# Expert choice in four partition groups, split combination products, 52 instead of 50 scans, and a second convolution on TensorE

**Trace summary.** How to read it: one execution, slowest core, us unless ns; L and a number is a source line. 1 busy time by engine, 2 the same in 40 slices (tenths; PEclk the granted TensorE clock), 3 DMA queues, 4 the chain that set the end, 5 groups by cost and what they waited for, 6 DMA issues and landing times.

```text
span 852.6 us, 15847 instructions
## 1 busy us (share of the span) xinstructions
PE 770.8 (90%) x6391; PEld 679.6 (80%) x6391; DVE 478.3 (56%) x957; ACT 373.5 (44%) x844; POOL 323.0 (38%) x280
## 2 busy tenths in 40 slices
PE   6889886986999999999998999999999999999457
PEld 4666655764789999999996577699999999997345
DVE  0363559979385333333245966475565757554875
ACT  0131228834047566666532279644544454423120
POOL 0530010799054444444401843354444544302430
PEclk9997997998989999999998999989999999999659
DMA  9700040000001551222004000103222322000000
GB/s 333 251 1 1 1 194 4 1 0 1 1 0 61 194 222 64 99 100 98 3 23 200 1 2 2 55 3 105 98 76 88 130 81 75 1 2 0 4 3 27
DMA packets 13286, 55.49 MB, mean 65 GB/s; under 512 B 2752, under 2 KB 4498, under 8 KB 9246
## 3 DMA queue, kind: packets, MB, share of 16 engines
q1 hardware_dynamic: 13214, 54.49, 17.4%
HBM read 53.90 MB, written 0.58 MB: 64 GB/s over the span
## 4 chain that ended last, share of the span: by engine, by line
PE 72%; DVE 14%; POOL 8%; ACT 3%; issue 2%; DMA 1%; SPq 0%; DVEq 0%; POOLq 0%; ACTq 0%
PE PS L454 68%; POOL bc L1065 4%; POOL bc L1064 3%; PE PS L816 1%; PE PS L659 1%; DVE bc L1674 1%; POOL rstd L1019 1%; DVE xn L1473 1%; PE PS L471 1%; DVE st L1452 1%; DVE bc L1732 1%; DVE bc L1955 1%; DVE h L1552 1%; DVE bc L1965 1%; ACT xT L1161 1%
## 5 line engine op out<-in xcount | busy, mean ns | idle before, releaser
L454 PE MATMUL PS<-bc_r 128*128 128x272 f32 x1568 | 308.8, 290 | 1.5 <-DVE w_in L1890 1.5
L454 PEld LDWEIGHTS PS<-bc_r 128*128 128x128 f32 x1568 | 252.1, 189 | 2.9 <-POOL ring_r L1105 1.4
L454 PE MATMUL PS<-bc_r,ring_r 128*128 128x272 f32 x784 | 225.6, 290 | 0.0
L454 PE MATMUL PS<-bc 32*32 32x68 f32 (+12 forms) x2006 | 147.8, 314 | 32.9 <-DVE bc L1983 14.6
L454 PEld LDWEIGHTS PS<-bc 32*32 32x32 f32 (+9 forms) x2006 | 102.5, 150 | 70.5 <-DVE bc L1983 16.3
L454 PEld LDWEIGHTS PS<-bc_r,ring_r 128*128 128x128 f32 x784 | 148.8, 190 | 0.0
L1077 POOL TENSOR_TENSOR ring_r<-ring,bc_r 128x512 fp32r<-128x512 f32 x64 | 86.6, 1357 | 96.5 <-ACT bc_r L1286 93.7
L1105 POOL TENSOR_TENSOR ring_r<-ring,bc_r 128x768 fp32r<-128x768 f32 x44 | 82.2, 1870 | 102.4 <-ACT bc_r L1375 98.9
L1773 DVE TENSOR_TENSOR bc_r<-w_in,bc_r 128x544 fp32r<-128x544 f32 x64 | 47.3, 742 | 117.8 <-ACT bc_r L1308 117.6
L454 PE MATMUL PS<-ring_r,bc_r 128*128 128x272 f32 x512 | 100.8, 292 | 1.6 <-ACT bc_r L1308 1.6
L1019 POOL TENSOR_TENSOR rstd<-var,cst 119x3 f32<-119x3 f32 (+3 forms) x16 | 14.1, 898 | 194.4 <-DVE var L1459 166.7
(11 more groups left out here) (256 smaller groups left out, 1024.7 us busy)
## 6 DMA issues: line engine op xcount, KB each, us to landing
ring<-ws_dram SPq DMA_DIRECT2D x11, 1536.0 KB, 6.8
ring<-ws_dram SPq DMA_DIRECT2D x16, 1024.0 KB, 4.9
bc<-w_cat_dram SPq DMA_DIRECT2D x1, 3080.0 KB, 14.0
bc<-weight_row SPq DMA_DIRECT2D x8, 272.0 KB, 5.3
bc<-w_o_dram SPq DMA_DIRECT2D x2, 1024.0 KB, 13.2
ring<-w_all_dram SPq DMA_DIRECT2D x8, 256.0 KB, 5.6
bc<-patches_dram SPq DMA_DIRECT2D x6, 272.0 KB, 4.2
w_in<-w_in_dram SPq DMA_DIRECT2D x1, 1024.0 KB, 5.8
```

The source lines that it names most:

```text
L454: return nc.tensor.matmul(dst, lhsT, rhs, start=start, stop=stop)
```

**Starting point.**

- median of 3 runs: 853.75 us (850.17 to 854.5)
- profiled execution, time / span: 854.93 us / 852.6 us
- busy: PE, DVE, ACT, POOL: 770.8, 478.3, 373.5, 323.0 us
- chain that ended last: PE, DVE, POOL, ACT: 72%, 14%, 8%, 3%
- expert choice: first VectorE instruction to the end of the last: 61.55 to 71.04 us
- state-space stage: first projection to the last gate's start: 117.76 to 231.73 us
- two-input VectorE operation on 544 / 256 elements a partition: 0.71 us / 0.42 us
- 24 single-pass (fp32r) products of 272 columns, chain at 266.04 us: 3.02 us
- granted TensorE clock, 72-121, 121-152, 152-179, 179-214 us: 0.83, 0.83, 1.00, 0.84

**Computes.**

```python
# layer 1, state space (512 channels, 16 states each)
xr = x @ W_in.T
x_ssm, res = xr[..., :inner], xr[..., inner:]
xc = depthwise_conv(x_ssm, conv_w)          # 4 taps, causal
x_conv = silu(xc + conv_b)
delta = softplus(x_conv)
A_d = exp(delta[..., None] * -exp(A_log))   # per channel and state
Bx = x_conv * x_conv
def step(h, inp):
    a_t, bx_t, c_t = inp
    h = a_t * h + bx_t[..., None]
    return h, c_t * jnp.sum(h, axis=-1)
y = y_ssm * silu(res) + D * x_conv
return y @ W_out.T

# layer 3, attention: attn = attn1 - lambda_full * attn2
```

**Modification.** The token choice is laid out over four groups of 32 partitions, so that each holds 7 images (the first group's further columns the last 4), and filler products are cut from 40 to 18; another 11 are put before the state-space projections. The combination's operands become fp32r, with the experts' outputs in a high and a low part. GpSimd steps 3 states in both groups, so VectorE scans 13 states of every chunk. Chunk 2's convolution moves from VectorE to TensorE, behind two more projections; two gates are made by ScalarE as Silu before the scans. In the third layer's attention the factor of the second map moves into the addition.

```diff
-STEPPED = (3, 4)
+STEPPED = (3, 3)
-        w_r0 = sb("w_r0", [KD, E0])
+        w_r0 = sb("w_r0", [KD, 4 * E0])
...
+        (GT, xp), _ = carve(BCR, TILES * 2 * E0 * GROUP + KD * 2 * E0 * BATCH + 2 * E0 * BATCH + 4 * 450 + 512,
+                            [(4, TOK), (4, 128), (4, 128), (8, D)])[0][0::3], None
...
+        taps = [hs_ring[:, 0, 0:512], w_tmp[:, :, :].rearrange("p a b -> p (a b)")]
...
+        SPARE = {"n1": (3, 11), "n0": (7, 8), ...
@@ TensorE, expert layer
-                for s in range(2):
+                for at, tiles in ((0, range(4)), (ROWS, [TILES - 1] * 4)):
                     for c in range(KD):
-                        last = mm(PS[0:E0, 2 + s, 0:HALF], w_r0[:, c, :], half(xT[:, c, :], s), c == 0, c == KD - 1)
+                        for z, i in enumerate(tiles):
+                            last = mm(PS[32 * z:32 * z + 32, 2, at:at + N[i]], w_r0[:, c, :],
+                                      xT[:, c, T0[i]:T0[i] + N[i]], c == 0, c == KD - 1)
-                keep_busy(7, 40)
+                keep_busy(7, 18)
...
-                        last = nc.tensor.transpose(PS[:N[i], 4, (2 * i + k) * E0:(2 * i + k + 1) * E0],
-                                                   sel[0:E0, k, T0[i]:T0[i] + N[i]], ident[0:E0, 0:E0])
+                        z, at = 32 * (i % 4), ROWS * (i // 4)
+                        last = mm(PS[:N[i], 4, (2 * i + k) * E0:(2 * i + k + 1) * E0],
+                                  sel[:, k, at:at + N[i]], ident[:, z:z + E0])
...
-                    for gk in range(4):
-                        last = mm(PS[:N[i], b, 0:D], GT[:, gk, T0[i]:T0[i] + N[i]], xp[:, gk, :], gk == 0, gk == 3)
+                    for gk in range(8):
+                        last = mm(PS[:N[i], b, 0:D], GT[:, gk % 4, T0[i]:T0[i] + N[i]], xp[:, gk, :], gk == 0, gk == 7)
@@ TensorE, state space
-                pe.wait_ge(sem("m_in"), 4)
+                for m in (4, 5):
+                    pe.wait_ge(sem("m_in"), m - 1)
+                    project_in(m, 2 * (m - 2))
                 pe.wait_ge(sem("m_taps"), 1)
-                for s in range(2):
...
-                last.then_inc(sem("m_conv3"), 1)
-                project_in(4, 4)
-                project_in(5, 6)
+                for c in (2, 3):
+                    for s in range(2):
+                        rows = xpad[:, c, :].rearrange("p (b t) -> p b t", b=BATCH)[:, 16 * s:16 * s + 16, :]
+                        for k in range(4):
+                            last = mm(PS[:, 2 * (c - 2) + s, 0:HALF].rearrange("p (b t) -> p b t", t=SEQ),
+                                      taps[c - 2][:, 128 * k:128 * k + 128], rows[:, :, k:k + SEQ], k == 0, k == 3)
+                    last.then_inc(sem("m_conv3"), 1)
                 for m in (6, 7):
-                    pe.wait_ge(sem("m_res"), m - 5)
+                    pe.wait_ge(sem("m_th"), m - 5)
...
-                scanned_sums(3, range(6))
+                scanned_sums(3, range(5))
                 stepped_sums(2, SCANNED[2])
-                stepped_sums(3, 6)
-                scanned_sums(3, range(6, 9), STEPPED[1])
+                stepped_sums(3, 5)
+                scanned_sums(3, range(5, 9), STEPPED[1])
                 pe.wait_ge(sem("m_t1"), 3)
                 pe.wait_ge(sem("m_y"), 2)
                 project_out(0, range(4))
+                scanned_sums(3, range(9, 11), STEPPED[1])
                 project_out(1, range(4))
-                scanned_sums(3, range(9, SCANNED[3]), STEPPED[1])
+                scanned_sums(3, range(11, SCANNED[3]), STEPPED[1])
@@ ScalarE, state space
+                    if c in (1, 2):
+                        act.wait_ge(sem("m_x"), INNER + c)
+                        A(halves(sres[:, c - 1, :]), both(2 * c + 2), ACT.Silu).then_inc(sem("m_th"), 1)
...
                             act.preload_act_table_set("exp_and_others")
-                            tanh_res(0)
-                            tanh_res(1)
-                        if c == 0 and n in (4, 6):
-                            tanh_res(n // 2)
-                        if c < 2 and 2 <= n < 2 + 2 * STEPPED[c]:
-                            decay_stepped(c, n - 2)
+                            tanh_res(2)
+                            tanh_res(3)
+                        if c < 2 and 2 <= n < 2 + STEPPED[c]:
+                            decay_stepped(c, 2 * (n - 2))
+                            decay_stepped(c, 2 * (n - 2) + 1)
@@ VectorE
-                top2(three(sg), const("rank17")[0:E0, :], [m8[0:E0, 0, :], m8[0:E0, 1, :]], r8[0:E0, :],
+                top2(three(sg), const("rank17"), [m8[:, 0, 0:lots], m8[:, 1, 0:lots]], r8[:, 0:lots],
...
+                for gk in range(4):
+                    dve.wait_ge(sem("f0_xp"), gk + 1)
+                    V.tensor_tensor(xp[:, 4 + gk, :], PS[:, gk, 0:D], as_f32(xp[:, gk, :]), ALU.subtract)\
+                        .then_inc(sem("f0_xl"), 1)
...
-                for c in range(INNER - 1):
+                for c in range(2):
                     conv(c)
...
                         if c == 0 and n == 1:
-                            gate_res(0)
-                            gate_res(1)
-                        if c == 0 and n in (4, 6):
-                            gate_res(n // 2)
+                            gate_res(2)
+                            gate_res(3)
                         if c == 2 and n in (3, 6):
                             gate_y(n // 3 - 1)
-                        if c == 3 and n == 9:
+                        if c == 3 and n == 8:
                             gate_y(2)
@@ VectorE, third layer's attention
-                    link(V.reciprocal(r, r))
-                    w = r.rearrange("p (h w) -> p h w", w=2)[:, :, 1]
-                    V.tensor_scalar(w, w, lt[:, 4:5], None, ALU.mult).then_inc(sem("a3_rs"), 1)
+                    V.reciprocal(r, r).then_inc(sem("a3_rs"), 1)
...
-                    V.tensor_tensor(pd3[:, u % 2, :].rearrange("p (h k) -> p h k", k=SLOT)[:, :, 0:SEQ],
-                                    p[:, :, 0, :], p[:, :, 1, :], ALU.add).then_inc(sem("a3_pd"), 1)
+                    V.scalar_tensor_tensor(pd3[:, u % 2, :].rearrange("p (h k) -> p h k", k=SLOT)[:, :, 0:SEQ],
+                                           p[:, :, 1, :], lt[:, 4:5], p[:, :, 0, :], ALU.mult, ALU.add)\
+                        .then_inc(sem("a3_pd"), 1)
```

More of the change, by code:

```diff
@@ L213, in build @@
             BC, 0, [(TILES, 2 * E0 * GROUP), (KD, 2 * E0 * BATCH), (2 * E0, BATCH), (4, 450), (512,),
-                    (4, TOK), (4, 128), (4, 128), (4, D), (6, 256)])
+                    (4, TOK), (4, 128), (4, 128), (8, D), (6, 256)])
+        (GT, xp), _ = carve(BCR, TILES * 2 * E0 * GROUP + KD * 2 * E0 * BATCH + 2 * E0 * BATCH + 4 * 450 + 512,
+                            [(4, TOK), (4, 128), (4, 128), (8, D)])[0][0::3], None
         assert f0b <= HEAD + TAIL - 14544, f0b
@@ L224, in build @@
         half_ident = misc[:, 0:128]
-        taps = w_tmp[:, :, :].rearrange("p a b -> p (a b)")
+        taps = [hs_ring[:, 0, 0:512], w_tmp[:, :, :].rearrange("p a b -> p (a b)")]
         flat_in = w_in[:, :, :].rearrange("p a b -> p (a b)")
@@ L308, in build @@
         FED = [x for x in NORMS if x != "n2"]
-        SPARE = {"n0": (7, 8), "n0f": (7, 14), "n1f": (7, 14), "n2b": (7, 14), "n2f": (5, 14), "n3": (7, 14), "n3f": (6, 12)}
+        SPARE = {"n1": (3, 11), "n0": (7, 8), "n0f": (7, 14), "n1f": (7, 14), "n2b": (7, 14), "n2f": (5, 14), "n3": (7, 14), "n3f": (6, 12)}
         MEASURED = [x for x in NORMS if x != "n2b"]
@@ L589, in _ @@
                     last.then_inc(sem("f0_x"), 1)
-                pe.wait_ge(sem("f0_xp"), 4)
+                pe.wait_ge(sem("f0_xl"), 4)
                 pe.wait_ge(sem("f0_GT"), 4)
@@ L631, in plane_sum @@
                     for s in range(2):
-                        last = mm(PS[:, 4 + 2 * (c % 2) + s, 0:HALF], half_ident, half(plane, s), n == 0, n == STATE - 1)
+                        last = mm(PS[:, 4 + 2 * (c % 2) + s, 0:HALF], ident if c < 2 else half_ident, half(plane, s),
+                                  n == 0, n == STATE - 1)
                     return last
@@ L639, in scanned_sums @@
                         if n == 0 and c < 2:
-                            pe.wait_ge(sem("m_res"), 3 + c)
+                            pe.wait_ge(sem("m_res"), 1 + c)
                         if n == 0 and c >= 2:
@@ L1051, in _ @@
                 nc.gpsimd.tensor_scalar(half_ident, ident, 0.5, 1.0, ALU.mult, ALU.mult)
-                for k in range(4):
-                    last = nc.gpsimd.tensor_scalar(taps[:, 128 * k:128 * k + 128], ident, m_small[:, INNER - 1, k:k + 1], 1.0,
-                                                   ALU.mult, ALU.mult)
+                for c in (2, 3):
+                    for k in range(4):
+                        last = nc.gpsimd.tensor_scalar(taps[c - 2][:, 128 * k:128 * k + 128], ident, m_small[:, c, k:k + 1], 1.0,
```

(22 more changed lines are left out.)

**Forecast.** One serial chain at a time was taken to bound the kernel. Gains of 6.0 (choice and router), 3.7 (combination), 11 (state space) and 1.8 us (attention) sum to 22.5 us, giving 831 us, range 823 to 840.

**Outcome.** New time over old: 0.9847, so faster.

The changed kernel takes 840.26 us in the median of four runs (837.98 to 842.14); the kernel before, in the same comparison, 854.05 us. The ratio is 0.9847, with a 95% interval of 0.9809 to 0.9885: 13.8 us less by the medians, where 22.5 us were forecast. The new time lies 0.26 us above the upper end of the range (823 to 840 us). The profiled execution spans 840.4 us; before, 852.6 us.

The account below looks back on a forecast made before the run.

Parts of the forecast that it names:

- GpSimd's part: State-space stage: GpSimd's second group, with three states instead of four, takes about 27.5 us instead of 34.5 us.
- GpSimd starts sooner: State-space stage: stepped decays issued two at a time, with two gates already done, start GpSimd some 4 us sooner.
- The convolution: State-space stage: TensorE's convolution of two chunks, after two projections, puts the first scan back by 1 to 3 us.
- The sum for the state-space stage: State-space stage: last gate some 11 us sooner in all, after which TensorE's backlog of sums limits it.
- the shrunken choice: Expert layer: VectorE's choice over four partition groups saves some 4.7 us, the router's products and sigmoid about 1.3 us more.
- the rival that made the kernel slower: State-space stage: late convolution delays scans, VectorE becomes the bound, TensorE at half clock after shorter fillers; about 860 us, slower 0.03.
- The combination: Expert layer: combining outputs by single-pass products of about 0.12 us instead of full-precision ones saves about 3.7 us.
- Layer 3's attention: Third layer's attention: one small VectorE operation of up to 0.37 us less in each of eight rounds, about 1.8 us.

**Why the direction was right and the size too large.**

**The main cause of the gain: GpSimd's second group of stepped states set the end of the state-space stage, and it is now three states long instead of four.** With that group alone put back to four states the changed kernel took 847.79 us instead of 840.26 us, and its state-space stage, from the norm ahead of it to VectorE's last gate, 120.07 us instead of 110.79 us. That is 9.3 us, more than the 7.1 us that the whole stage gained. 5.9 us are GpSimd's own; 3.5 us lie behind it, in TensorE's sums. With four states TensorE idled 6.06 us for GpSimd and did its next records at a granted clock of 0.51, the lower of its two levels; with three it idled 0.45 us and ran at 1.00. That clock is about 2.5 us of the 3.5 us, four more records of products the rest. The prediction had GpSimd's part (34.5 to about 27.5 us, measured 28.5) and left TensorE's clock behind it out of the sum. The Trainium skill, "TensorE: Matmul & The Clock Gate", What's actually happening (Part 1), says that the throttled state is the default and that activity releases it. These windows agree: 0.51 behind the long wait, 1.00 behind the short one. The two more scans cost the end nothing that shows: VectorE still waited 6.49 us for TensorE before the last gate.

**GpSimd starts sooner: right.** About 4 us were forecast; from ScalarE's exponentials to GpSimd's first step it is 13.89 us instead of 18.28 us, 4.4 us. With ScalarE's stepped decays issued one at a time again it was 15.74 us and the stage 1.85 us longer, so the pairs bring 1.85 us. The remaining 2.5 us would be the gates made beforehand; they were not tried alone.

**The convolution: the failed term.** The prediction put the first scan 1 to 3 us back for a second chunk's convolution on TensorE, behind two more projections. Beside it stood the price of the one chunk that TensorE did before, 3.95 us, and no working led from there to 1 to 3 us. The two chunks take 3.84 us each, one behind the other, and from the first projection to the exponentials it is 20.69 us instead of 16.07 us: 4.6 us lost, of which 3.5 us are the second convolution and 1.1 us the later start behind the projections. It is lost although the first chunk's projection was drained 1.6 us sooner (TensorE's granted clock was 1.00 there, before 0.56). With the third chunk's convolution back on VectorE, which had time for it beside the projections, the exponentials came 3.7 us sooner, the stage took 107.13 us and the kernel 836.42 us, inside the forecast range. So this part of the change costs 3.7 us and gives nothing back that these runs show.

**The sum for the state-space stage did not follow from its terms.** About 7 us for the shorter group and 4 us for GpSimd's earlier start, less 1 to 3 us for the convolution, are 8 to 10 us; 11 us went into the sum, so the loss was not taken off. Measured, the group gave 6.0 us and the earlier start 4.4 us, the convolution took 4.6 us, and the sums behind the group fell by 1.4 us (18.04 to 16.59 us for the same 72 records): with 0.1 us lost in the first group, 7.1 us.

**The expert layer: the shrunken choice was right, what stands behind it was left out.** 6.0 us were forecast for the choice and the router's products, and 5.5 us came (4.46 us on VectorE, 1.06 us ahead of it). But the choice must then be turned round on TensorE, for the gather, by 10 full-precision products (20 records) in place of 10 transposes: 2.79 us instead of 1.06 us in the profiled execution, and the gather behind it 0.6 us longer. With the filler cut TensorE idled 1.63 us ahead of the turn (before 1.09), and its granted clock was 0.70 in the turn (before 1.00). With 25 fillers instead of 18 the turn took 2.08 us at 1.00, and turn and gather together 9.22 us, as before the change (9.24), instead of 10.85 to 11.75 us in the four executions with 18. In one of those four the turn too ran at 1.00, so the filler does not settle the clock of the turn alone. The forecast sum had nothing for the turn or the gather; the clock after a shorter filler stood only in the rival that made the kernel slower.

**The combination: mis-sized by the clock.** 3.7 us were forecast from products of about 0.12 us; the profiled execution gained 2.1 us. The 40 products took 6.53 us, the first of them at a granted clock of 0.53 (101.2 to 104.9 us). In three of four other executions they began at 1.00 and took 5.0 us, as forecast. What decides at which level they begin was not found.

**Layer 3's attention: nearly the right sum, by luck, from a wrong row.** 1.8 us were forecast, from a row of 0.37 us that was taken for the operation removed. It is a reciprocal, which stayed. The multiplication that went took 0.24 us, and the addition that takes it in rose from 0.44 to 0.56 us; a round falls by 0.15 us, 1.2 us in eight. The whole stretch took 70.05 us in the profiled execution and 69.99 to 71.34 us in four executions with another part of the change undone or altered, before 72.25 us.

**Two microseconds that are not the change's.** Layer 1's expert network, which the change leaves as it was, took 2.1 us longer in the profiled execution (214.53 against 212.47 us). In those four executions, which leave it alone too, the same stretch took 214.64, 212.48, 212.89 and 212.89 us, so it varies from execution to execution. The strongest rival of the prediction, a slower kernel near 860 us from late scans and a bound VectorE, did not come: the first scan was 4.6 us late in its stage, but GpSimd's chain fell by more.

**What to carry to other kernels.**

Where several engines meet at one end, ask of every piece that is moved whether its new engine is the one the next stage waits for: VectorE did the third chunk beside the projections, and on TensorE the same work stood in line. When the rows give the price of a piece that is now done twice in a line, carry that price into the sum, and add up the terms once more: here 3.95 us stood beside a loss of 1 to 3 us, and neither was in the total. And when another engine's work is shortened, look whether the filler that covers the wait for it still reaches to the next work: with 18 fillers the gather behind the choice began at half the clock in four executions of four, with 25 at the full one.

**What the runs showed that was not expected.**

The same products of the changed kernel's combination took 6.53, 6.67, 5.00, 5.02 and 4.99 us in five executions, with nothing changed near them but, in one, the filler long before. The windows of the changed kernel, the run with 25 fillers and the run with four states show the difference in the granted clock (the last figure but two) and in how many records were done:

```profile
101.20:104.90 3.70, 3.69 (x18) 3.69 (x19) 0.42 (x1) 0.00 (x0) 0.00 (x0) 0.53 0.00 0
```
```profile
98.20:101.90 3.70, 3.63 (x30) 3.63 (x31) 1.66 (x6) 0.00 (x0) 0.00 (x0) 1.00 0.02 4
```
```profile
100.00:103.70 3.70, 3.69 (x31) 3.70 (x32) 1.72 (x5) 0.00 (x0) 0.00 (x0) 1.00 0.00 0
```

About 1.5 us of one stage come and go so; a part worth less than that is read from its own rows, not from the whole time. The Trainium skill, "TensorE: Matmul & The Clock Gate", What's actually happening (Part 1), says that the count of slow products at a kernel's start varies from run to run. These five executions show the like in the middle of a kernel.

GpSimd's steps of 192 elements, 0.62 us and 0.89 us in turn as a rule, took 0.97 and 1.25 us beside VectorE's gates (timeline of the changed kernel):

```profile
178.52 0.62 POOL L1073 TENSOR_TENSOR bc<-bc 128x192 f32<-128x192 f32 x1
...
179.91 0.77 DVE L1738 TENSOR_TENSOR bc<-bc 128x544 f32<-128x544 f32 x1
180.19 0.97 POOL L1073 TENSOR_TENSOR bc<-bc 128x192 f32<-128x192 f32 x1
...
181.24 1.25 POOL L1074 TENSOR_TENSOR bc<-bc 128x192 f32<-128x192 f32 x1
```

The Trainium skill, "GPSIMD Engine Reference", Specifications, says that GpSimd's interfaces to SBUF, the on-chip memory, are shared with VectorE, and that they contend when a VectorE instruction has two inputs there. The trace agrees: the gate's operation at 179.91 us reads two. Four of the second group's steps were lengthened so, beside two gates, by 0.33 to 0.36 us each, 1.4 us together. That is the whole of what the second group (28.51 us) takes beyond the first (27.15 us), and it covers the 1 us by which the forecast of 27.5 us was short.
